# A fused attention and expert layer: late stacks through the score banks, and 14 down products in three rounded parts

## What was changed

1. The selection products of the late tile go into the two score banks, with one copy of 128x1024 each in place of two of 128x512; they come at steps 11, 13, 16, 18 in place of 14, 17, 21, 23. The gate and up products no longer wait for them; the scores do.
2. The steps without an expert half are others, and the late queries and keys are rounded at steps 5 and 12 in place of 9 and 14.
3. For 14 units of the late tile the down product is three fp32r matmuls in place of one fp32 matmul. Their weights are rounded in four pieces (ScalarE the rounded number, GpSimd the rest) into buffers that are no longer used; so is each unit's chain, by a copy on ScalarE and a subtraction on GpSimd.
4. The unused products ahead of the transposes of x (they write a bank that nobody reads) are 5, then 3 after the variance, then 3 after the shift, in place of 17 at once. ScalarE rounds the second part of the attention weights ahead of the first normalisation.
5. A heads' DMA has a semaphore for each half of the heads.

```diff
-PAUSES = (-5, 1, 4, 13, 17, 22, 23, 72)
+PAUSES = (-1, 1, 2, 54, 55, 65)
-ROUND_STEPS = (9, 14)
+ROUND_STEPS = (5, 12)
-REWARM = 17
+REWARM = (5, 3, 3)
-ROUTE_STEP = 9
+ROUTE_STEP = 10
-W_STEPS = (2, 30)
-SELECT_STEPS = (14, 17, 21, 23)
-SPREAD_STEP = 6
+W_STEPS = (2, 31)
+SELECT_STEPS = (11, 13, 16, 18)
+SPREAD_STEP = 3
+ROUNDED = tuple(m for m in range(12, 27) if m % KINDS)
+WD_STEPS = (23, 25, 27, 30)
...
-        return min(2 * (m + DOWN_LAG), m + MU + DOWN_LAG + 1)
+        return min(2 * (m + DOWN_LAG) + 2 * (m >= ROUNDED[0]), m + MU + DOWN_LAG + 1)
...
             def select_late(k, s):
                 n, f = divmod(k, GROUPS // 2)
                 pe.wait_ge(qk2_done, 2 + n + 1)
-                wait(pe, a_done, halves_before(s, 0))
-                wait(pe, b_done, halves_before(s, 1))
-                wait(pe, late_used, 2 * k)
+                wait(pe, p_done, sum(LAG + 2 * a < s for a in range(AP)))
+                wait(pe, late_used, k)
                 for second in range(2):
-                    for e, bank in enumerate((GB, UB)):
-                        last = select_group(n, 2 * f + e, bank[:, :], second)
+                    for e in range(2):
+                        last = select_group(n, 2 * f + e, SCP[:, e * T:(e + 1) * T], second)
...
             def scores(a):
+                    wait(pe, late_used, selects_by(LAG + 2 * a))
...
             def down(m):
+                if m in ROUNDED:
+                    n = turns_of(m)
+                    w1, w2 = parts_of(n)
+                    pe.wait_ge(wd2_done, piece_of(n) + 1)
+                    pe.wait_ge(r1_done, n + 1)
+                    x1 = first_part[n % SPARE]
+                    pe.matmul(YB[:, :], w1, x1, start=False, stop=False)
+                    pe.matmul(YB[:, :], w2, x1, start=False, stop=False)
+                    pe.wait_ge(r2_done, n + 1)
+                    pe.matmul(YB[:, :], w1, second_part[n % SPARE], start=False, stop=(e == KINDS - 1)).then_inc(d_done, 1)
+                    return
...
-            warm(REWARM, MB, V[:, 0:NA, :, :].rearrange("p a h c -> p (a h c)")[:, 0:P])
+            warm(REWARM[0], MB, V[:, 0:NA, :, :].rearrange("p a h c -> p (a h c)")[:, 0:P])
+            pe.wait_ge(var_done, 1)
+            warm(REWARM[1], MB, V[:, 0:NA, :, :].rearrange("p a h c -> p (a h c)")[:, 0:P])
+            pe.wait_ge(shift_done, 1)
+            warm(REWARM[2], MB, V[:, 0:NA, :, :].rearrange("p a h c -> p (a h c)")[:, 0:P])
...
+            def round_chain(m):
+                n = turns_of(m)
...
+                act.wait_ge(c_done, pair_of(m) + 1)
+                if n >= SPARE:
+                    act.wait_ge(d_done, ROUNDED[n - SPARE] + 1)
+                act.activation(first_part[n % SPARE], chain[:, m % CHAIN, :], ACT.Copy).then_inc(r1_done, 1)
...
+            def rest_chain(m):
+                n = turns_of(m)
+                pool.wait_ge(r1_done, n + 1)
+                if n >= SPARE:
+                    pool.wait_ge(d_done, ROUNDED[n - SPARE] + 1)
+                pool.tensor_tensor(second_part[n % SPARE], chain[:, m % CHAIN, :], raw(first_part[n % SPARE]), ALU.subtract).then_inc(r2_done, 1)
```

More of the change, by code:

```diff
@@ L58 @@
 FIRST = -4
-PAUSES = (-5, 1, 4, 13, 17, 22, 23, 72)
+PAUSES = (-1, 1, 2, 54, 55, 65)
 QM_SLOTS = 6
-FIRST_SELECTS = (1, 2)
+FIRST_SELECTS = (0, 2)
 FILL = 3
@@ L80 @@
 DOWN_LAG = 6
-Y_STEP = 52
-W_STEPS = (2, 30)
-SELECT_STEPS = (14, 17, 21, 23)
-SPREAD_STEP = 6
+ROUND_LAG = 1
+Y_STEP = 53
+W_STEPS = (2, 31)
+SELECT_STEPS = (11, 13, 16, 18)
+SPREAD_STEP = 3
 CHUNKS = (0, 5, 11, KINDS)
+ROUNDED = tuple(m for m in range(12, 27) if m % KINDS)
+SPARE = 2
+WD_STEPS = (23, 25, 27, 30)
+WD_PIECES = (0, 5, 8, 10, len(ROUNDED))
 def constants():
@@ L182, in expert_split_at, with selects_by @@
         return e if q % 2 == 0 and CHUNKS[2] <= e < KINDS else None
[L184 to L188, removed]
+    def selects_by(s):
+        return sum(k <= s for k in SELECT_STEPS)
     LAST_Y = ("y", NT - 1)
@@ L262, in program @@
         yt = sb("yt", [P, T])
+        first_part = [QS[:, 0, n, :] for n in range(SPARE)]
+        second_part = [QS[:, 0, SPARE + n, :] for n in range(SPARE)]
+        wd1 = (wa[:, :, :].rearrange("p n c -> p (n c)"), sel[:, :, :, :].rearrange("p n k c -> p (n k c)"))
+        wd2 = (qk1[:, :, :].rearrange("p n c -> p (n c)"), qk2[:, :, :].rearrange("p n c -> p (n c)"))
         wT = sb("wT", [E, T])
@@ L284, in program @@
         qm_clear = sem("qm_clear")
-        q_in = [sem(f"q_in{n}") for n in range(AU // 2)]
+        q_in = [[sem(f"q_in{n}_{hp}") for hp in range(2)] for n in range(AU // 2)]
         sel_ready = sem("sel_ready")
@@ L290, in program @@
         wd_in = sem("wd_in")
+        wd1_done = sem("wd1_done")
+        wd2_done = sem("wd2_done")
+        r1_done = sem("r1_done")
+        r2_done = sem("r2_done")
         stats_done = sem("stats_done")
@@ L353, in program, with down_piece @@
         raw = lambda ap: ap.bitcast(F32)
+        turns_of = lambda m: sum(k < m for k in ROUNDED)
+        parts_of = lambda n: (wd1[n // 10][:, n % 10 * 128:n % 10 * 128 + 128], wd2[n // 8][:, n % 8 * 128:n % 8 * 128 + 128])
+        piece_of = lambda n: sum(n >= k for k in WD_PIECES[1:])
+        def down_piece(k):
+            n, end = WD_PIECES[k], WD_PIECES[k + 1]
+            size, e = (end - n) * 128, ROUNDED[n] % KINDS
+            return wd[:, e:e + end - n, :].rearrange("p e c -> p (e c)"), wd1[n // 10][:, n % 10 * 128:n % 10 * 128 + size], wd2[n // 8][:, n % 8 * 128:n % 8 * 128 + size]
         splits_before = lambda e: 2 + e - CHUNKS[1] if e else 0
@@ L383, in spread_heads @@
                 if i:
-                    sp.wait_ge(late_used, 2 * f + 2)
+                    sp.wait_ge(late_used, f + 1)
                 else:
@@ L392, in spread_heads @@
                     r = slice(HSTACK * h, HSTACK * (h + 1))
-                    sp.dma_start(raw(QM[r, u:u + 2, h, :]), raw(QS[r, i, 2 * f:2 * f + 2, j * L:(j + 1) * L])).then_inc(q_in[n], 16)
+                    sp.dma_start(raw(QM[r, u:u + 2, h, :]), raw(QS[r, i, 2 * f:2 * f + 2, j * L:(j + 1) * L])).then_inc(q_in[n][h // 2], 16)
             def keep_weights(i):
@@ L592, in maxima @@
                 i, j = divmod(b, NB)
-                if u % 2 == 0 and hp == 0:
-                    pe.wait_ge(q_in[u // 2], 16 * GH)
+                if u % 2 == 0:
+                    pe.wait_ge(q_in[u // 2][hp], 16 * GH // 2)
                 if i == 0:
@@ L597, in maxima @@
                 elif hp == 0:
-                    pe.wait_ge(late_used, GROUPS + g + 1)
+                    pe.wait_ge(late_used, 2 + g // 2 + 1)
                 wait(pe, mx_used, a)
@@ L678, in gate @@
                 wait(pe, a_done, m)
-                wait(pe, late_used, 2 * selects_by(2 * m) - 1)
                 first(m, 0, GB, g_done)
@@ L685, in up @@
                 wait(pe, b_done, m)
-                wait(pe, late_used, 2 * selects_by(2 * m + 1))
                 first(m, 1, UB, u_done)
@@ L795, in keep_late_selected @@
                 act.wait_ge(late_selected, k + 1)
[L796 to L800, removed]
+                place = (QS, KS)[n][:, 1, 2 * f:2 * f + 2, :].rearrange("p g t -> p (g t)")
+                if n:
+                    act.activation(place, SCP[:, :], ACT.Identity, bias=tab[:, C_ONE:C_ONE + 1]).then_inc(late_used, 1)
+                else:
+                    act.activation(place, SCP[:, :], ACT.Copy).then_inc(late_used, 1)
             def read(use, out, src, func=ACT.Copy, **kw):
@@ L837, in tanh @@
                 act.wait_ge(g_done, m + 1)
-                wait(act, d_done, m - CHAIN + 1)
+                if m - CHAIN in ROUNDED:
+                    act.wait_ge(r2_done, turns_of(m - CHAIN) + 1)
+                else:
+                    wait(act, d_done, m - CHAIN + 1)
                 if m < 2:
@@ L843, in tanh, with round_wd @@
                 act.activation(chain[:, m % CHAIN, :], GB[:, :], ACT.Tanh, scale=0.5).then_inc(t_done, 1)
+            def round_wd(k):
+                if k == 0:
+                    act.wait_ge(wd_in, 16)
+                    act.wait_ge(proj_done, 8)
+                    act.wait_ge(late_selected, len(SELECT_STEPS))
+                whole, w1, _ = down_piece(k)
+                act.activation(w1, whole, ACT.Copy).then_inc(wd1_done, 1)
+            def round_chain(m):
+                n = turns_of(m)
+                if n == 0:
+                    for u in range(AU // 4):
+                        for hp in range(2):
+                            act.wait_ge(q_in[u][hp], 16 * GH // 2)
+                act.wait_ge(c_done, pair_of(m) + 1)
+                if n >= SPARE:
+                    act.wait_ge(d_done, ROUNDED[n - SPARE] + 1)
+                act.activation(first_part[n % SPARE], chain[:, m % CHAIN, :], ACT.Copy).then_inc(r1_done, 1)
             def keep_y(i):
@@ L865, in _ @@
             round_wa(0)
+            round_wa(1)
             normalise(0)
-            round_wa(1)
```

(18 more changed lines are left out.)

## What the kernel has to compute

```python
xn = layernorm(x)                                   # 128 features
q, k, v = xn @ Wq.T + bq, xn @ Wk.T + bk, xn @ Wv.T + bv      # 16 heads of 8
q, k = rope(q), rope(k)
attn = softmax(q @ k.T / sqrt(8)) @ v               # 256 keys per batch
a = attn @ Wo.T + bo
scores = sigmoid(xn @ router.T)                     # 32 experts, the best 4 in the best 2 of 4 groups
w = 2.5 * normalised scores of the chosen experts, 0 for the others
routed = sum_e w[e] * ((silu(xn @ gate[e].T) * (xn @ up[e].T)) @ down[e].T)
shared = (silu(xn @ sgate.T) * (xn @ sup.T)) @ sdown.T
out = x + a + routed + shared
```

## Where the time went without the edit

| what | value |
|---|---|
| time, median of 3 | 184.75 us |
| the profiled execution | 183.58 us; span 181.8 us on its slowest core, 179.5 us on its fastest |
| granted clock of the cores | 0.988 to 0.998 of full |
| TensorE busy | 167.1 us (92%), 980 matmuls |
| VectorE, ScalarE, GpSimd busy | 110.4 us (61%), 90.8 us (50%), 75.5 us (42%) |
| the chain that ended last | TensorE 74%, DMA 7%, VectorE 6%, issue 5%, ScalarE 3%, GpSimd 1% |
| TensorE busy in 25 to 35 us, 35 to 50 us, 50 to 70 us | 7.21, 13.38, 16.44 us |
| TensorE busy in 70 to 165 us | all of it |
| one multiplication by the routing weights (L986, GpSimd, 128x512) | 1282 ns, 32 of them |
| one exponential (L827, ScalarE, 128x1024) | 1020 ns, 30 of them |
| load of the last experts' weights (0.77 MB) | on the chain that ended last with 10.49 us, from 56.71 us |

### One profiled run, no edit

How to read it: one execution, slowest core, us unless ns; L and a number is a source line. 1 busy time by engine, 2 the same in 40 slices (tenths; PEclk the granted TensorE clock), 3 DMA queues, 4 the chain that set the end, 5 groups by cost and what they waited for, 6 DMA issues and landing times.

```text
span 181.8 us, 3654 instructions; the slowest of 8 cores (179.5 to 181.8 us)
## 1 busy us (share of the span) xinstructions
PE 167.1 (92%) x980; PEld 111.8 (61%) x980; DVE 110.4 (61%) x245; ACT 90.8 (50%) x152; POOL 75.5 (42%) x75
## 2 busy tenths in 40 slices
PE   5999985799798959999999999999999999999992
PEld 5987854567354625566756656775675578556430
DVE  1637896788857562568655755875587566535121
ACT  0459684466753735556654534445445354355311
POOL 8436700759746305315829802233242222235200
PEclk9999999999999996999999999999999999999999
DMA  4859012074007993050065605602503920000001
GB/s 154 191 182 371 17 30 58 14 174 105 5 0 163 225 210 85 22 143 1 0 158 121 134 21 121 137 1 46 119 1 118 247 44 3 0 1 4 0 0 58
DMA packets 9986, 15.83 MB, mean 87 GB/s; under 512 B 1584, under 2 KB 4528, under 8 KB 9840
## 3 DMA queue, kind: packets, MB, share of 16 engines
q1 hardware_dynamic: 8720, 14.59, 32.5%
q10 hardware_dynamic: 1248, 1.02, 2.0%
HBM read 13.31 MB, written 0.66 MB: 77 GB/s over the span
## 4 chain that ended last, share of the span: by engine, by line
PE 74%; DMA 7%; DVE 6%; issue 5%; SPq 3%; ACT 3%; POOL 1%; DVEq 0%; ACTq 0%; POOLq 0%
PE y_bank L699 15%; PE misc_bank L635 7%; PE max_banks L604 7%; PE score_banks L620 6%; PE misc_bank L467 6%; DMA stage<-moe_w 6%; PE up_bank L471 4%; PE gate_bank L471 4%; PE up_bank L473 3%; PE gate_bank L473 3%; PE gate_bank L472 3%; PE up_bank L472 3%; DVE MX L1180 3%; PE misc_bank L647 2%; SPq L393 1%
## 5 line engine op out<-in xcount | busy, mean ns | idle before, releaser
L986 POOL TENSOR_TENSOR chain<-chain,WB 128x512 f32<-128x512 f32 x32 | 40.8, 1282 | 46.2 <-DVE chain L1219 46.2
L1219 DVE SCALAR_TENSOR_TENSOR chain<-chain,up_bank 128x512 f32<-128x512 f32 x34 | 23.3, 687 | 33.9 <-PE up_bank L473 33.7
L1180 DVE TENSOR_REDUCE MX<-max_banks 128x4 f32<-128x1024 f32 x32 | 39.0, 1219 | 4.0 <-PE max_banks L604 3.9
L843 ACT ACTIVATE chain<-gate_bank 128x512 f32<-128x512 f32 x34 | 20.3, 597 | 35.8 <-PE gate_bank L473 35.8
L699 PE MATMUL y_bank<-chain,wd 128*128 128x512 f32 x68 | 35.7, 609 | 0.0
L827 ACT ACTIVATE PT<-score_banks 128x1024 f32<-128x1024 f32 x30 | 30.6, 1020 | 1.5 <-PE score_banks L620 1.3
L1213 DVE SCALAR_TENSOR_TENSOR chain<-chain,gate_bank 128x512 f32<-128x512 f32 x34 | 23.4, 687 | 11.3 <-ACT chain L843 10.6
L604 PE MATMUL max_banks<-KS,QM 96*128 96x256 f32 x128 | 22.5, 299 | 2.2 <-DMA QM<-QS 1.7
L604 PEld LDWEIGHTS max_banks<-KS,QM 96*128 96x128 f32 x128 | 18.9, 193 | 8.4 <-issue 7.0
L620 PE MATMUL score_banks<-QM,KS 97*128 97x512 f32 x60 | 19.2, 402 | 0.0
L471 PE MATMUL up_bank<-xs,wm 128*128 128x512 f32 x34 | 18.8, 552 | 0.0
(11 more groups left out here) (193 smaller groups left out, 229.6 us busy)
## 6 DMA issues: line engine op xcount, KB each, us to landing
WB<-wide SPq DMA_DIRECT2D x32, 256.0 KB, 4.8
stage<-moe_w SPq DMA_DIRECT2D x2, 768.0 KB, 8.0
QM<-QS SPq DMA_DIRECT2D x32, 48.0 KB
wd<-moe_w SPq DMA_DIRECT2D x1, 1088.0 KB, 8.0
WB<-moe_w SPq DMA_DIRECT2D x1, 640.0 KB, 9.3
y<-x_all SPq DMA_DIRECT2D x4, 128.0 KB, 1.7
PT<-attn_w SPq DMA_DIRECT2D x1, 336.0 KB, 5.7
x_all<-x SPq DMA_DIRECT2D x1, 256.0 KB, 3.8
```

What stands on the lines that cost most here:

```text
L986: pool.tensor_tensor(chain[:, m % CHAIN, :], chain[:, m % CHAIN, :], WB[:, w % WIDE_SLOTS, r % 2, :], ALU.mult).then_inc(c_done, 1)
L1180: v.tensor_reduce(MX[:, u % 2, 2 * hp:2 * hp + 2, :], MXP[:, :].rearrange("p (h q c) -> p h q c", h=2, q=QB), AX.X, ALU.max, negate=True). ...
L1219: v.scalar_tensor_tensor(ch, ch, 0.5, UB[:, :], ALU.mult, ALU.mult).then_inc(b_done, 1)
```

## On the chip

Run time went down by 4.1%.

The change makes the kernel 4.1% faster: 176.65 us, the median of 4 runs (175.46 to 177.82), against 184.77 us; the ratio is 0.9592 with a 95% interval of 0.9527 to 0.9658. Run again on another chip, in five rounds with the kernel before, the ratio was 0.9517 (0.9471 to 0.9563), 175.11 us against 184.01 us. 180.2 us was predicted, with 177.8 as the lower end of the range. Runs in which the cores of one die were disturbed are in the medians and left out of the ratios.

A forecast was written before the change was run, and what follows sets the result against it. TensorE was taken to bound the kernel, busy without a gap from 70 to 165 us. The terms 1.2 + 1.8 + 2.4 - 0.8 = 4.6 us took 184.75 to about 180.2 us, between 177.8 and 183.3 us.

The forecast's parts named there:

- The start: Before the transposes of x: with six fewer unused products the chain should come about 1.2 us earlier.
- The late stacks: TensorE's waits around the late tile's selection products: of 3.8 us, 1.8 us counted on as saved.
- the new waits: Score banks: selections wait for an exponential, scores for a copy of about 1 us; last experts wanted four steps earlier.
- The new wait behind the last experts' load: Late stacks: the last experts are wanted four steps earlier while their load starts only a little earlier.
- The down products: Stretch where TensorE has no gap: three rounded matmuls save 0.17 us per unit, 2.4 us for 14 units.
- 0.8 us for new waits: Down products: taken off for waits brought by 14 copies on ScalarE and 14 subtractions on GpSimd.
- the 0.5 us in each of 14 units: ScalarE, waiting for GpSimd, holds exponentials back and TensorE waits; end near 187 us; chance 0.08 for slower by over 0.3%.

The follow-up runs named there:

- the old pauses: Kernel after with only the steps without an expert half as before (13, 17, 22, 23 in place of 54, 55, 65): 178.33 us, ratio 0.9651.

## Review

### Why the kernel got faster than predicted

The main cause of the 8.1 us is that TensorE waits less before the long stretch in which it hardly waits at all, and what it does earlier, or is spared there, comes off the end. On cores at full clock it takes 157.7 us from the first gate product to its last instruction before the change and 150.9 us after it. It waits 9.1 us of that before and 3.9 us after: 2.3 us less before the first maxima and 3.1 us less from there to step 24. Only 1.6 us of the difference is work. Put back alone, the old late stacks (selected in the banks of gate and up, with four steps without an expert half before step 24) made the kernel 179.86 us (ratio to the kernel before 0.9755) and the old first stacks (selected one expert half later, the first maxima waiting for four heads' transfers) 179.76 us (0.9708), against 0.9592 and 0.9517 in two measurements of the whole change. The fp32 down products put back alone gave 177.03 us (0.9597).

- **The start: too large.** The prediction counted 1.2 us, as the distance between the end of the last normalisation (11.13 us) and the end of the unused products (12.49 us) on one core. With the 17 products put back, the kernel was 0.5 us slower by the ratios, and the first gate product came 0.4 us later on the mean of eight cores. The one core did not stand for the others: the unused products hold the transposes only where x landed early. On three of the eight cores of the kernel before they had ended when the normalisation was done, and there fewer of them gain nothing.

- **The first stacks: missing from the sum.** This is the step that failed. The prediction went from the unused products straight to the late stacks, and had no term for the first selection, which comes one expert half earlier, nor for the semaphore for each half of the heads. The kernel before had shown the wait: the first maxima stood 1.70 us for the transfers of QS, in the timeline of its core 5 (start, length, in brackets the wait):

```profile
28.93 0.71 PE L604 MATMUL max_banks<-KS,QM 96*128 96x256 f32 x4 [1.70 <-DMA QM<-QS]
```

  With the change the first maxima are 2.2 us nearer to the first gate product (9.3 to 7.2 us). Putting back both parts together, the earlier selection and the waiting for two heads and not four, takes 1.9 us of that away. About 1.0 us is the selection, by which the first transfer is issued earlier against the first gate product. On the two cores that stayed at full clock all of the 1.9 us was there at the end.

- **The late stacks: mis-sized.** The prediction named three waits of TensorE, 3.8 us together, and gave 2.0 us of them back for the new waits, which left 1.8 us. Put back, the old late stacks cost 3.0 to 4.4 us. On cores at full clock it is 2.6 us, 1.4 us by the banks with the earlier selection and rounding, and 1.2 us by the places of the pauses. The second is what the sum of waits can't show: from the first maxima to step 24 the kernel takes 46.7 us as against 45.3 us, which looks like a loss, but TensorE is busy in 43.7 us of it and not 39.5. Four expert halves (three matmuls of 0.23 us each) and two down products (0.86 us each), 4 x 0.69 + 2 x 0.86 = 4.5 us, have moved in. The new wait behind the last experts' load, which the prediction feared, is real and differs from core to core: the score product behind the last late stack waited between nothing and 1.2 us in one execution, and 2.8 us on one core of another.

- **The clock: not in the sum.** In the kernel before, TensorE's clock fell from 2.4 to 1.2 GHz for a while between 49 and 73 us on 5 of 8 cores of the profiled execution; in the kernel after on none in one profiled execution and on 2 in another. On those five cores the stretch from the first maxima to step 24 takes 46.8 us and on the three others 45.4 us. Since the time is that of the slowest core, one such core can be enough. This is core 3 of the kernel before, in stretches of 8 us (granted clock third from the right):

```profile
60.00:68.00 8.00, 6.37 (x40) 4.15 (x31) 5.24 (x12) 4.52 (x8) 2.02 (x3) 1.00 0.99 227
68.00:76.00 8.00, 8.00 (x41) 4.65 (x42) 3.00 (x12) 4.56 (x8) 3.45 (x4) 0.79 0.18 46
76.00:84.00 8.00, 8.00 (x50) 5.15 (x49) 5.52 (x10) 4.30 (x7) 2.21 (x3) 1.00 0.38 88
```

  A granted 0.79 over 8 us is 1.7 us of lost clock. With the old late stacks put back alone, the clock fell on 4 of 8 cores, on all four between 46 and 53 us; with the old first stacks on 6, on five of them between 28 and 37 us, soon behind the wait of the first maxima. So a part of what each of the two is worth is clock; on the other cores it is the 2.6 and 1.9 us above.

- **The down products: right in mechanism and nearly in size.** Predicted were 14 x 0.17 = 2.4 us less 0.8 us for new waits, 1.6 us. Without the rounded products the part from step 24 on takes 1.9 us more (99.1 for 97.2 us), and from the first maxima to the end, where two executions of the whole change differ by 0.5 us, it is 1.5 to 2.0 us; three rounded matmuls take 0.70 us on the chain, one fp32 product 0.86 us. The 0.8 us of new waits didn't come there: between steps 24 and 62 TensorE waits 0.8 us with the rounding and 0.7 us without. ScalarE does stand waiting for GpSimd's products, as feared (4.4 us in the profile after), but this reaches TensorE with no more than that 0.1 us, not with the 0.5 us in each of 14 units by which the kernel would have become slower. The Trainium skill, in "FP8 and Floating Point Precision", section "TensorE Precision Notes", says that true FP32 takes four passes through the array. The traces agree: 0.86 us for 512 columns is close to four times the 0.23 us of one rounded matmul, and three of those take the place of four passes.

By what each costs when put back, the terms at full clock are: first stacks 1.9 us, late stacks 2.6, down products 1.5 to 2.0, start 0.4 to 0.5, together 6.4 to 7.0 us. The means over such cores differ by 7.2 us (TensorE ends at 177.1 us in before and 169.9 us in after). So the terms account for most of it; the rest, 0.2 to 0.8 us, is about the size of the 0.5 us by which two executions of the same kernel differ, and no run assigns it. The clock fall of most cores of before, 1.4 to 1.7 us each, comes on top. How the 8.1 us of the slowest core split between clock and waiting exactly stays open, since which core falls changes from run to run, and the interval of each ratio alone is 0.9 to 2.1 us to each side.

### What to carry to other kernels

When a kernel ends in a long stretch in which one engine never waits, measure every earlier stretch by that engine's busy time and not by its length: a stretch that got longer can be the gain, if it took in work from later. Go through the diff hunk by hunk and give each its own term, also the small ones: a semaphore for half of a transfer and a selection one half earlier were worth 1.9 us, as much as the 14 down products in three parts (1.5 to 2.0 us). And compare cores between the same instructions, with the clock of each beside it, before a difference of 1% in the time of the slowest core is put down to anything.

### What the runs showed of the hardware

TensorE's clock can fall with short waits alone before it. On core 3 of the kernel before, the longest wait between 60 and 76 us was 1.0 us, in front of the gate product at 67.99 us, and soon behind it the same matmuls took twice as long (start, length):

```profile
67.99 0.47 PE L471 MATMUL gate_bank<-xs,wm 128*128 128x512 f32 x1 [1.03 <-POOL wm L927]
68.30 0.40 PE L472 MATMUL gate_bank<-xs,wm 128*128 128x512 f32 x1
...
70.30 1.84 PE L604 MATMUL max_banks<-KS,QM 96*128 96x256 f32 x4
...
75.52 0.71 PE L604 MATMUL max_banks<-KS,QM 96*128 96x256 f32 x4
```

The Trainium skill, in "TensorE: Matmul & The Clock Gate", section "A second HAM failure mode: psum-queue depth-cycling", tells of a kernel in which frequent short idling between groups of matmuls was enough to make the clock swing. The traces agree in kind: in the 8 us ahead of the fall TensorE was busy for 6.37 us, with no wait longer than 1.03 us. In the profiled executions every core that fell has a mean granted clock of at most 0.991, and every other core at least 0.995. Over the runs that the ratios use, a mean below 0.9925 stands for 102 of 120 cores of the kernel before, for 27 of 32 with the old late stacks, 12 of 24 with the old first stacks, 11 of 24 with the old pauses, 1 of 32 with the fp32 down products, none of 40 with the old unused products, and for 6 of 72 of the kernel after. So on this core no single wait looked long, and the fall is rare in those kernels in which most of the waits before step 24 are gone. That the waits bring it about is the likely reading, since with the old late stacks, first stacks or pauses put back the count is up; no run changed the waits alone, with the order of the work kept.
